# A graph layer with attention, a key/value mixer and routed experts: logits as projection columns, a sort that skips padding, single key/value tiles, and the mix moved into the attention

**Profile.** How to read it: one execution, slowest core, us unless ns; L and a number is a source line. 1 busy time by engine, 2 the same in 40 slices (tenths; PEclk the granted TensorE clock), 3 DMA queues, 4 the chain that set the end, 5 groups by cost and what they waited for, 6 DMA issues and landing times. The chain is left out here.

```text
span 3409.0 us, 48235 instructions
## 1 busy us (share of the span) xinstructions
PE 2506.9 (74%) x11829; PEld 1882.1 (55%) x11830; DVE 2116.3 (62%) x3731; ACT 823.3 (24%) x3238; POOL 1991.4 (58%) x1969
## 2 busy tenths in 40 slices
PE   3346776795777777777777777777777768699998
PEld 2223343564655555665655556566565658476665
DVE  5789657885666666666666666566666676152534
ACT  2226665231111111111111111111111124222222
POOL 2239877205777777777777777777777734111111
PEclk8669998897888888888888888888888865699999
DMA  9310000002333333333333333333333343222220
GB/s 259 97 35 0 0 0 0 0 0 72 106 106 106 106 106 107 106 106 106 106 106 106 106 106 106 106 106 106 106 106 106 106 119 139 94 78 93 90 81 10
DMA packets 131248, 298.77 MB, mean 88 GB/s; under 512 B 29435, under 2 KB 58531, under 8 KB 131084
## 3 DMA queue, kind: packets, MB, share of 16 engines
q0 software_dynamic: 82384, 224.79, 24.0%
q1 hardware_dynamic: 48828, 73.56, 6.9%
HBM read 253.29 MB, written 49.89 MB: 89 GB/s over the span
## 5 line engine op out<-in xcount | busy, mean ns | idle before, releaser
L913 POOL DMA_INDIRECT e_rows<-node_table,e_index x1568 | 1484.1, 946 | 472.5 <-issue 440.0
L1090 PE MATMUL ps<-e_msgsb,e_hotsb 128*128 128x260 f32 x3904 | 1070.4, 435 | 3.2
L1090 PEld LDWEIGHTS ps<-e_msgsb,e_hotsb 128*128 128x128 f32 x3904 | 845.1, 223 | 177.7 <-DVE e_msgsb L979 29.9
L979 DVE TENSOR_TENSOR e_msgsb<-e_rows,ps 128x1024 f32<-128x1024 f32 x490 | 574.5, 1214 | 0.3 <-ACT ps L1036 0.3
L958 DVE TENSOR_REDUCE e_vals<-ps 128x64 f32<-128x192 f32 x245 | 87.0, 355 | 627.6 <-SPq L887 627.6
L1079 PE MATMUL ps<-src_parts,e_hottr 128*128 x1960 | 88.6, 175 | 507.3 <-ACT e_hottr L1028 500.0
L1036 ACT ACTIVATE ps<-e_rawsb 128x32 f32<-128x32 f32 x245 | 49.3, 201 | 1645.9 <-DVE e_rawsb L966 1645.9
L1079 PEld LDWEIGHTS ps<-src_parts,e_hottr 128*128 128x128 bf16 x1960 | 71.6, 98 | 587.7 <-issue 578.1
L1068 PE MATMUL ps<-ident,e_hotsb 128*128 128x128 f32 x1968 | 337.6, 327 | 21.3 <-DVE e_hotsb L947 8.5
L947 DVE TENSOR_TENSOR e_hotsb<-iota,ps 128x1024 f32<-128x1024 f32 x247 | 301.6, 1221 | 10.0 <-DVE ps L941 0.6
L1468 POOL DMA_INDIRECT out_x<-xt_all x64 | 64.8, 1012 | 406.7 <-DVE xt_all L1586 405.5
(11 more groups left out here) (229 smaller groups left out, 3009.1 us busy)
## 6 DMA issues: line engine op xcount, KB each, us to landing
e_rows<-node_table,e_index POOLq DMA_INDIRECT x1568
expert_slots<-blank SPq DMA_DIRECT2D x1, 15677.0 KB
xt_all<-expert_slots SPq DMA_DIRECT2D x7, 1799.0 KB
w_a<-in_L_ffn_w SPq DMA_DIRECT2D x8, 1024.0 KB, 6.3
w_b<-in_L_ffn_w SPq DMA_DIRECT2D x8, 1024.0 KB, 10.8
node_table<-n_row SPq DMA_DIRECT2D x7, 910.0 KB, 4.2
acc<-in_x SPq DMA_DIRECT2D x6, 896.0 KB, 11.6
out_x<-acc SPq DMA_DIRECT2D x6, 896.0 KB
```

The lines of the kernel that those rows point to most:

```text
L913: nc.gpsimd.indirect_dma_start(out=rows[:, at:at + ROW], out_offset=None, in_=m.table, in_offset=bass.IndirectOffsetOnAxis(ap=index[q][:, ...
L979: nc.vector.tensor_tensor(msg[:, buf, t, 0:D].rearrange("p t (h d) -> p t h d", h=HEADS), part[:, t, 0:D].rearrange("p t (h d) -> p t h d" ...
L1090: ins = nc.tensor.matmul(ps_out[buf][:, 0:ROW], hot[:, hot_buf, t * P:(t + 1) * P], msg[:, buf, t, :], start=t == 0, stop=t == GT - 1)
```

**Starting point.**

| what | us |
| --- | --- |
| median of 3 runs (3414.91 to 3416.41) | 3415.03 |
| the profiled execution | 3410.71 |
| its span | 3409.0 |
| busy: TensorE, VectorE, GpSimd, ScalarE | 2506.9, 2116.3, 1991.4, 823.3 |
| node stage: from 0 to about | 215 |
| sort, until the first gathers, at about | 797 |
| attention and routing, until the experts' rows land, at about | 2946 |

**Task.**

```python
xn = layernorm(x)
# graph attention, 4 heads of 64
h = xn @ W; h = where(isnan(h), 0, h)
h_l, h_r = (a_l * h).sum(-1), (a_r * h).sum(-1)
e = leaky_relu(h_l[src] + h_r[dst])            # softmax over the edges of one src
gnn = segment_sum(softmax(e)[:, :, None] * h[dst], src)
# mixer, 8 heads of 64
q, k, v = split(xn @ Wqkv.T)
k, v = instance_norm(k), instance_norm(v)      # over each head's 64 columns
mix = (q @ (k^T v) / n) @ Wout.T + bout
x = x + gnn + mix
# eight experts with capacity, one expert per node
x = x + ffn(layernorm(x))
```

**Patch.**

- Logits: eight columns, W times a_l and W times a_r summed over each head, are appended to W, so that the projection gives the logits. NaN entries of W are found by a comparison and a column sum, and set to zero in these columns.
- ScalarE normalizes (scale and bias of an activation) and writes the transposed tile straight into `xt_all`; VectorE keeps statistics, masking and the copies. The stage's loops are written out.
- Sort: the exchanges of the first ten levels leave out columns from 1568 on, which hold only padding.
- Keys and values: 49 single tiles, written out, instead of 25 pairs in loops; no copy of the tile ahead of the projection; the variances of k and v are multiplied before a pow of 8 columns instead of 16 columns before the product.
- The mix leaves the sort and is done in the attention, one tile in four steps, with x loaded from HBM again, since `acc`, which held x, is cleared at the start of the sort. The bank of `scales` is single now.

```diff
-KV_FIRST, KV_AFTER = 15, {1: 3, 3: 3, 5: 3, 7: 1}
-MIXER_AFTER, MIX_AFTER = 7, {8: 3, 9: 8, 10: 4, 11: 7, 12: 3}
+REAL = -(-(SHORT + 1) // 32) * 32
+KV_FIRST, KV_AFTER = 21, {1: 4, 3: 4, 5: 4, 6: 1, 7: 4, 8: 1, 9: 4, 10: 2, 11: 4}
+MIXER_AFTER = 12
...
 node_rows, VectorE:
+            for s in range(2):
+                then(nc.vector.tensor_tensor(w_times, w_clean, a_sb[:, s:s + 1, :].to_broadcast([P, KC, D]), ALU.mult))
+                then(nc.vector.tensor_reduce(w_sb[:, :, D + s * HEADS:D + (s + 1) * HEADS],
+                                             w_times.rearrange("p k (h d) -> p k h d", h=HEADS), AX, ALU.add))
...
-                for k in range(CT):
-                    nc.vector.tensor_scalar(xn[:, k, :], x_all[:, ds((g * CT + k) * D, D)], mv[:, k, 0:1],
-                                            rstd[:, k:k + 1], ALU.subtract, ALU.mult).then_inc(xn_ok, 1)
...
-                nc.vector.tensor_tensor(prod[1], row[q][:, :, 0:D], a_sb[:, 1:2, :].to_broadcast([P, CT, D]),
-                                        ALU.mult).then_inc(link_v, 1)
...
-                    last = nc.vector.tensor_reduce(logits[:, :, 4 * s:4 * s + 4],
+                dve.wait_ge(h_copied, (g + 1) * CT)
+                then(nc.vector.tensor_tensor(mask[:, :, :], hc[q][:, :, 0:D], hc[q][:, :, 0:D], ALU.is_equal))
+                then(nc.vector.copy_predicated(logits, row_real[:, :, :], hc[q][:, :, D:D + LG]))
+                dve.wait_ge(cleared, g + 1)
+                nc.vector.tensor_copy(row[q][:, :, D:ROW], logits[:, :, HEADS:LG])
+                nc.vector.copy_predicated(row[q][:, :, 0:D], mask[:, :, :], hc[q][:, :, 0:D]).then_inc(row_ok, 1)
 ScalarE:
+                nc.scalar.activation(xn[g % 2][:, k, :], x_all[:, i * D:(i + 1) * D], ACT.Identity,
+                                     bias=shift[:, i:i + 1], scale=rstd[:, i:i + 1]).then_inc(xn_ok, 1)
 GpSimd:
+                if g >= 2:
+                    pool.wait_ge(row_out[g % 2], 16 * (g // 2))
+                nc.gpsimd.memset(row[g % 2][:, :, 0:D], 0.0).then_inc(cleared, 1)
...
 edge_sort, GpSimd:
+            nc.gpsimd.memset(m.acc[:, :], 0.0)
+                nc.gpsimd.tensor_scalar(var[q][:, :], var[q][:, :], EPS, None, ALU.add).then_inc(scale_ok, 1)
+                nc.gpsimd.tensor_tensor(scale[:, :], var[q][:, 0:MH], var[q][:, MH:2 * MH],
+                                        ALU.mult).then_inc(scale_ok, 1)
+                nc.gpsimd.tensor_tensor(scale[:, :], scale[:, :], power[:, :], ALU.pow).then_inc(scale_ok, 1)
 VectorE:
-            def exchange(dist, mirror=False):
+            def exchange(dist, mirror=False, real=COLS):
+                span = 2 * dist
+                end = real // span * span
+                if real - end and span <= 256:
+                    end += span
+                rest = max(real - end, 0)
...
             for k in range(2, LB):
-                exchange(1 << (k - 1), mirror=True)
+                exchange(1 << (k - 1), mirror=True, real=REAL)
                 for j in range(k - 2, -1, -1):
-                    exchange(1 << j)
+                    exchange(1 << j, real=REAL)
...
 attention_steps, ScalarE, once in four steps:
+                if mixes:
+                    act.wait_ge(mixed, g + (PRIME + 1))
+                    act.sem_inc(m.held, 1)
+                    nc.scalar.activation(m.xt_all[:, ds(g * D, D)], ps_mix, ACT.Copy)
+                if loads:
+                    load_x(g + 1, whole)
+                    take_xk(g + 1)
 TensorE, once in four steps:
+                for c in range(KC):
+                    nc.tensor.matmul(ps_mix, xk[:, c * P:(c + 1) * P], m.mixer[:, c, :], start=c == 0, stop=False)
+                nc.tensor.matmul(ps_mix, m.ones[0:1, :], b_row[0:1, :], start=False, stop=False)
+                nc.tensor.matmul(ps_mix, m.ident[:, :], x_tile[:, :], start=False, stop=True).then_inc(mixed, 1)
```

More of the change, by code:

```diff
@@ L18 @@
 HEADS, HD = 4, 64
+ROOT_HD = HD ** -0.5
 MH, INNER = 8, 512
@@ L129, in node_rows @@
-        link_v, row_ok, row_out = sem("n_link"), sem("n_row"), [sem(f"n_out{q}") for q in range(2)]
+        nan_ok, nan_summed, w_ok = sem("n_nan"), sem("n_nansum"), sem("n_wok")
+        measured, var_ok, std_ok, rstd_ok = sem("n_meas"), sem("n_var"), sem("n_std"), sem("n_rstd")
+        xn_ok, xt_ok, xs_ok, h_ok, h_copied = (sem(f"n_{n}") for n in ("xn", "xt", "xs", "h", "hc"))
+        cleared, link_v, row_ok = sem("n_clr"), sem("n_link"), sem("n_row")
+        row_out = [sem(f"n_out{q}") for q in range(2)]
@@ L130, in node_rows @@
         hr_max, all_max = sem("n_hrmax"), sem("n_allmax")
-        w_sb = sb("n_wsb", [P, KC, D])
+        LG = 2 * HEADS
         x_all = m.x_all
[L133 to L140, removed]
+        a_sb = m.dst_of[:, 0:2 * D].bitcast(F32).rearrange("p (s c) -> p s c", s=2)
@@ new lines, in node_rows @@
+        w_nan = m.dst_of[:, 2 * D:2 * D + KC * D].bitcast(F32).rearrange("p (k c) -> p k c", k=KC)
+        w_sb = m.dst_of[:, 4 * D:4 * D + KC * (D + LG)].bitcast(F32).rearrange("p (k c) -> p k c", k=KC)
+        col_ok = m.src_of[:, 0:D].bitcast(I32)
+        stats = m.src_of[:, D:D + NT * 6].rearrange("p (t s) -> p t s", s=6)
+        mask = m.keys[0][:, 0:CT * D].bitcast(I32).rearrange("p (t c) -> p t c", c=D)
+        mv = sb("n_mv", [P, NT, 2])
+        var, std, rstd, shift = (sb(f"n_{n}sb", [P, NT]) for n in ("var", "std", "rstd", "shift"))
@@ L141, in node_rows @@
+        xn = [sb(f"n_xnsb{q}", [P, CT, D]) for q in range(2)]
+        hc = [sb(f"n_hcsb{q}", [P, CT, D + LG]) for q in range(2)]
+        row_real = sb("n_rowreal", [P, CT, LG], I32)
         row = [sb(f"n_row{q}", [P, CT, ROW]) for q in range(2)]
-        prod = (m.keys[0][:, 0:CT * D].rearrange("p (t c) -> p t c", c=D), mask[:, :, :].bitcast(F32))
+        w_clean, w_times = (mask[:, i * KC:(i + 1) * KC, :].bitcast(F32) for i in range(2))
         peak = sb("n_peak", [P, HEADS])
         top = sb("n_top", [P, HEADS])
-        psx, psh = m.ps[0:2], m.ps[2:4]
+        psx, psh, ps_nan = m.ps[0:2], m.ps[2:4], m.ps[4]
@@ L191, in _ @@
             table = m.table.rearrange("(t p) c -> p t c", p=P)
[L193 to L197, removed]
+            for g in range(CH):
+                sp.wait_ge(row_ok, g + 1)
+                sp.dma_start(table[:, g * CT:(g + 1) * CT, :], row[g % 2][:, :, :]).then_inc(row_out[g % 2], 16)
             for q in range(2):
-                sp.wait_ge(row_out[q], PRIME + 16 * ((CH + 1 - q) // 2))
+                sp.wait_ge(row_out[q], 16 * ((CH + 1 - q) // 2))
             sp.wait_ge(zeroed, 32)
@@ L204, in _, with then @@
         def _(dve):
-            for s in (measured, var_ok, xn_ok, link_v, row_ok):
-                dve.sem_inc(s, PRIME)
+            links = [0]
+            def then(ins):
+                ins.then_inc(link_v, 1)
+                links[0] += 1
+                dve.wait_ge(link_v, links[0])
             nc.vector.memset(x_all[:, (NT - 1) * D:(NT + 1) * D], 0.0).then_inc(padded, 1)
-            nc.vector.memset(m.hlr[:, NT * 8:(NT + 1) * 8], 0.0)
             nc.vector.memset(m.xt_all[:, NT * D:(NT + 2) * D], 0.0)
+            nc.vector.memset(m.hlr[:, :], 0.0)
@@ new lines, in _ @@
+            then(nc.vector.memset(w_clean, 0.0))
+            dve.wait_ge(w_in, 16)
+            nc.vector.tensor_tensor(w_nan[:, :, :], w_sb[:, :, 0:D], w_sb[:, :, 0:D], ALU.not_equal).then_inc(nan_ok, 1)
+            dve.wait_ge(nan_summed, 1)
+            then(nc.vector.tensor_scalar(col_ok[:, :], ps_nan[:, 0:D], 0.0, None, ALU.is_equal))
+            for k in range(KC):
+                last = nc.vector.copy_predicated(w_clean[:, k, :], col_ok[:, :], w_sb[:, k, 0:D])
+            then(last)
@@ L214, in measure @@
-                dve.sem_inc(m.held, 1)
-                for k in range(CT):
-                    last = nc.vector.bn_stats(stats[:, k, :], x_all[:, ds((g * CT + k) * D, D)])
+                dve.wait_ge(x_in[g], 16 if g < CH - 1 else 32)
+                tiles = slice(g * CT, (g + 1) * CT)
+                for t in range(g * CT, (g + 1) * CT):
+                    last = nc.vector.bn_stats(stats[:, t, :], x_all[:, t * D:(t + 1) * D])
                 last.then_inc(measured, 1)
-                dve.wait_ge(measured, g * MEASURES + (PRIME + 1))
@@ L219, in measure @@
-                dve.sem_inc(m.held, 1)
-                for k in range(CT):
-                    last = nc.vector.bn_aggr(mv[:, k, :], stats[:, k, :])
+                dve.wait_ge(measured, 2 * g + 1)
+                for t in range(g * CT, (g + 1) * CT):
+                    last = nc.vector.bn_aggr(mv[:, t, :], stats[:, t, :])
                 last.then_inc(measured, 1)
-                dve.wait_ge(measured, g * MEASURES + (PRIME + 2))
-                nc.vector.tensor_scalar(var[:, :], mv[:, :, 1], EPS, None, ALU.add).then_inc(var_ok, 1)
@@ L264, in _ @@
-            measure(0)
[L265 to L270, removed]
+                dve.wait_ge(measured, 2 * g + 2)
```

(267 more changed lines are left out.)

200 lines of the change are left out of this document (50 added, 150 removed).

**Effect.** The edit saved 4.4% of the run time.

The changed kernel takes 3264.76 us (median of 4 runs, 3263.5 to 3265.66) against 3414.97 us on the same chip: a ratio of 0.9563, 95% interval 0.9552 to 0.9574. The two traces, cut at the same four events, say where the 145 us of span between them come from. (The profiled run of the kernel before, 3410.71 us, lies 4 us under its median, so the medians differ by 150.) The middle columns give the time of the event since the start of the span, in us; the last one gives the change in length of the stage that ends with it.

What follows compares the result with a forecast made beforehand. VectorE was taken to bound the node stage (after a wait behind the blank fill) and the sort, gathers the attention. Minus 60, 54, 10, 30 and 0 give minus 154, less a few for straight-line code: 3265 us, range 3220 to 3315.

Steps and rivals of the forecast that it cites:

- Node stage: Stage before the sort: VectorE sets the pace, four chunks of about 10 us follow the blank fill's wait; minus 60 us.
- First transpose: In the sort: 21 key/value tiles of about 5 us end before VectorE's first phase does, removing its wait; minus 54 us.
- Both parts named: At the sort's first transpose: 21 key/value tiles ahead instead of 30, and a pow over 8 columns instead of 16.
- Later transposes: Later turns of the sort: VectorE waits less for TensorE because the mix is gone from there; about minus 10 us.
- Padding: In the sort: skipped padding takes about 22% off 55 of the 147 exchanges of 2.6 us; minus 30 us.
- Attention: Paced by 1568 gathers; the mix adds some 1.8 us of TensorE to four steps, inside idle time: 0, or some microseconds.
- longer straight-line code: Cost of the written-out code, no stage named: a few microseconds taken off the forecast gain of 154 us.

**Why the time came out where it was forecast, and which terms did not.**

The main cause, as measured: 59 us come from the node stage and 71 us from shorter waits of VectorE for TensorE's transposes in the sort. With the new node stage alone put into the old kernel it gained 59 us. With the old order of the key/value tiles and the old 16-column pow put back together the changed kernel lost 71 us, and the waits returned to 113.4 us (111.7 before, 31.8 after). Sorting all columns again cost 28 us. A GpSimd memset moved to the sort's start takes about 10 us back, as the trace shows it (one instruction of VectorE takes 10.3 us in place of 0.5). These give 59 + 71 + 28 - 10 = 148 us, where 149 were measured (4.37% of 3415).

- **Node stage, forecast minus 60: minus 58.7.** The bound was right: the third chunk waited for a row store queued behind the blank fill, until 102.2 us (forecast 103). The four chunks that follow took 40 us, as the forecast of 10 us each has it, but for another reason, so that the size was luck: VectorE did not set their pace. It stood 13.8 us in them waiting for ScalarE's copies (24.3 us in all seven), and a normalizing pass on ScalarE takes 0.59 us, not about 0.4. The new node stage put into the old kernel gave the whole 59 us; no run separates its edits.
- **First transpose, forecast minus 54: minus 52.1** (53.36 to 1.28 us). A key/value tile took 5.7 us, not about 5, but the last one ahead of this transpose still ended 17 us before VectorE got there. Both parts named were needed: with only the old order put back the wait was 25.6 us, with only the old pow 10.1 us, with both 56.9 us.
- **Later transposes, forecast minus 10: minus 28** (58.3 to 30.5 us). This term was mis-sized and put down to the wrong work. The mix stood ahead of a transpose that VectorE waited 5.78 us for, some 4 us more than at one with little ahead of it (1.6 us). Three others had waits of 9.7 to 10.4 us each, with six key/value tiles listed ahead of them, where four stand now. With the old order back alone they were 6.1 us each, with the old pow too 9.6 to 10.4.
- **Padding, forecast minus 30: minus 18 between the traces.** The skipped work is worth 28 us, as putting it back showed; the other 8 to 10 us were lost. The likely reason is that GpSimd's tiles now run beside exchanges and hold some of them, where VectorE used to stand idle for a part of the tiles. Two runs bear it out: with all columns sorted, and the waits still short, the exchanges took 391.0 us where the kernel before took 382.8; with the old order and the old pow back, and VectorE idle for 113.4 us again, they took 354.3 us, 10 less than in the changed kernel.
- **Attention, forecast 0: plus 1.4.** The gathers keep their pace, 947 ns against 946, with the mix and 48 tile loads beside them. The mix takes 2.4 us of TensorE a tile (118.6 us in all), not 1.8, but TensorE had that time to spare: it still waits 427 us for ScalarE in this stage, where it waited 500.
- **Not forecast: plus 10.** The 10.93 us memset of `acc`, moved from the sort's end to its start, held a 128x8 instruction of VectorE for 10.35 us. Moved back behind the last tile it freed that one (0.17 us) and held a sign flip for 10.16 us, and the time did not change.

So it was luck that the total (3264.76 us, forecast 3265) agreed within a microsecond, as missed terms cancelled: 18 us more from the later transposes, against 12 us less from the exchanges and 10 us for the memset. The few microseconds forecast for longer straight-line code were not measured by any run.

**What to carry to other kernels.**

Where an engine takes its work in program order, count what is listed ahead of each piece that another engine waits for: number times length, against the time at which the waiter arrives; both factors cut the wait, and they do not add: putting back the number alone cost 38 us here, the length alone 4 us, both 71 us. Work hidden beside a busy engine still has a price if the two hold each other: compare the same instruction alone and beside its neighbour before calling it hidden. When a total agrees with a forecast, check it by stage.

**What the hardware showed that was not expected.**

- GpSimd's memset of 10.93 us held two `tensor_scalar` instructions of VectorE (128x8, 10.35 us, and 128x2048, 10.16 us) and let `tensor_tensor` exchanges pass at 1.22 us. Eight 128x1 `tensor_scalar` instructions that started with it were not held (0.58 us together). GpSimd's multiply, which reads SBUF, did hold an exchange (1.95 us). The Trainium skill, "SBUF — State Buffer", section "Who interferes with whom", says that a VectorE instruction with two SBUF inputs contends with GpSimd instructions that read SBUF, not with those that only write, and that one in a 2-port mode, which `tensor_scalar` can enter, contends with GpSimd, the one that issues first holding the other for its whole length. The traces agree with these times; they do not show which mode an instruction ran in.
- The hold works both ways. GpSimd's 128x8 multiply took 0.20 us while VectorE stood still in the kernel before, and 0.88 us beside exchanges, as its timeline there shows:

```profile
379.77 0.88 POOL L468 TENSOR_TENSOR k_scalesb<-k_scalesb 128x8 f32<-128x8 f32 x1
...
407.10 0.20 POOL L468 TENSOR_TENSOR k_scalesb<-k_scalesb 128x8 f32<-128x8 f32 x1
```

The 16-column pow took 2.90 us alone and 3.75 to 3.88 us beside exchanges. Largely for this reason a tile cost the old kernel 8.0 us in the sort's first phase and 5.4 us once VectorE had stopped to wait; of these 5.4 us GpSimd itself waited 0.4 to 1.1 for ScalarE.
